# Earlier warm-up products, an input scale without a clip, and moved floors and fillers in a one-core Perceiver layer

### Which function is being tuned?

```python
def _act_quant(x):
    scale = 127.0 / jnp.clip(jnp.max(jnp.abs(x), axis=-1, keepdims=True), 1e-05)
    xq = jnp.clip(jnp.round(x * scale), -128.0, 127.0) / scale
    return x + jax.lax.stop_gradient(xq - x)
def _bitlinear(x, w):
    return jnp.einsum('bsi,oi->bso', _act_quant(x), _weight_quant(w))   # weights to -1, 0, 1 times a mean
...
gate = jax.nn.silu(_bitlinear(x, w_gate))
up = _bitlinear(x, w_up)
return _bitlinear(gate * up, w_down)
...
# x is (2, 256, 256); attention is causal, so 256 of the 4096 context rows matter
x = x + cross_attention(_layernorm(x), ctx_1024)      # 16 heads of 16
x = x + self_attention(_layernorm(x))                 # one score matrix over 1024 columns
x = x + ffn(_layernorm(x))                            # 256 -> 1024 -> 256
```

### What was edited?

The row's absolute maximum `xabs` is no longer multiplied by `rstd` and clipped on VectorE. The scale becomes `max(-127/xabs, rcap)`, with `rcap = -127/1e-5 * rstd` from GpSimd; both are negative, so this is the smaller of two scales in size. GpSimd multiplies `xabs * rstd` itself and clips within the multiplications that make the gate and up scales. The hidden floors of tiles 2 and 3 are computed together, behind the rounding of hidden tile 0. The warm-up becomes ten products of ones with ones, which wait for one constant instead of four. Three filler products change place, and the down product of tile 1 is split around the turn of tile 2 (down of tile 2 was already in halves).

```diff
 @block.gpsimd
+            pool.memset(ones32[:], 1.0).then_inc(consts, 1)
             pool.memset(ident32[:], 0.0).then_inc(ident_zero, 1)
             pool.memset(mask16[:], 0.0).then_inc(ident_zero, 1)
-            pool.memset(ones32[:], 1.0).then_inc(consts, 1)
...
-            def input_scales(tiles):
+            def gate_scale(tiles):
                 at = slice(tiles[0], tiles[-1] + 1)
                 pool.wait_ge(wthr_done, 1)
-                pool.wait_ge(xclip_done, tiles[-1] + 1)
-                pool.tensor_scalar(gscale[:, at], xclip[:, at], wmean127[:, 0:1], None, ALU.mult).then_inc(gu_scale, len(tiles))
-                pool_mark(pool.tensor_scalar(uscale[:, at], xclip[:, at], wmean127[:, 1:2], None, ALU.mult))
+                pool.wait_ge(xabs_done, tiles[-1] + 1)
+                pool_mark(pool.tensor_tensor(xmax[:, at], xabs[:, at], rstd[:, at], ALU.mult))
+                pool.tensor_scalar(gscale[:, at], xmax[:, at], QEPS, wmean127[:, 0:1], ALU.max, ALU.mult).then_inc(gu_scale, len(tiles))
+
+            def hidden_floor(tiles):
+                at = slice(tiles[0], tiles[-1] + 1)
+                pool_mark(pool.tensor_scalar(uscale[:, at], xmax[:, at], QEPS, wmean127[:, 1:2], ALU.max, ALU.mult))
                 pool_mark(pool.tensor_tensor(urec[:, at], uscale[:, at], mone[:, at], ALU.pow))
                 pool.tensor_scalar(hfloor[:, at], urec[:, at], QEPS / QMAX, None, ALU.mult).then_inc(hfloor_done, len(tiles))
+
+            def scale_cap(tiles, at):
+                cols = slice(tiles[0], tiles[-1] + 1)
+                pool.wait_ge(rstd_done, at)
+                pool.tensor_scalar(rcap[:, cols], rstd[:, cols], -QMAX / QEPS, None, ALU.mult).then_inc(rcap_done, len(tiles))
...
-            input_scales(range(0, QT))
+            scale_cap(range(0, QT), 5)
+            gate_scale(range(0, QT))
+            hidden_floor(range(0, QT))
             for r in range(QT, NT):
                 pool.wait_ge(moments_done, 2 * NT + r + 1)
                 rstd_of([r])
+                scale_cap([r], 6 + r - QT)
             for r in range(QT, NT):
-                input_scales([r])
+                gate_scale([r])
...
             h_pool_mult(0)
             h_round(0)
+            hidden_floor(range(QT, NT))
             h_round(1)
 @block.tensor
-                    mm(bank(i, P), ident32[:], ones32[:], start=True, stop=True)
+                    mm(bank(i, P), ones32[:], ones32[:], start=True, stop=True)
...
-            pe.wait_ge(consts, 4)
-            keep_warm(8, 0)
+            pe.wait_ge(consts, 1)
+            keep_warm(10, 0)
...
+            pe.wait_ge(consts, 4)
             xn_turn(0)
...
-            wqk(range(9, 11))
+            wqk(range(9, 12))
             l2_quad(1, 2)
             attn_turn(0)
-            wqk(range(11, 13))
+            wqk(range(12, 14))
             oproj(0)
-            wqk(range(13, 16))
+            wqk(range(14, 16))
...
             h_turn(1)
-            down(1)
+            down(1, 0)
             h_turn(2)
+            down(1, 1)
             down(2, 0)
 @block.vector
             def q_abs(r):
                 dve.wait_ge(xcen_done, r + 1)
-                mark(dve.tensor_reduce(xabs[:, r:r + 1], xcen[:, r, :], AX, ALU.max, apply_absolute_value=True))
-                return marked()
-
-            def q_clip(tiles, at, n):
-                dve.wait_ge(rstd_done, at + 1)
-                settle(n)
-                for r in tiles:
-                    dve.tensor_scalar(xclip[:, r:r + 1], xabs[:, r:r + 1], rstd[:, r:r + 1], QEPS, ALU.mult, ALU.max)\
-                        .then_inc(xclip_done, 1)
+                dve.tensor_reduce(xabs[:, r:r + 1], xcen[:, r, :], AX, ALU.max, apply_absolute_value=True).then_inc(xabs_done, 1)
 
             def q_scale(tiles):
                 at = slice(tiles[0], tiles[-1] + 1)
-                dve.wait_ge(xclip_done, tiles[-1] + 1)
-                step(dve.reciprocal(xrec[:, at], xclip[:, at]))
-                dve.scalar_tensor_tensor(out=xqs[:, at], in0=rstd[:, at], scalar=-QMAX, in1=xrec[:, at],
-                                         op0=ALU.mult, op1=ALU.mult).then_inc(xqs_done, len(tiles))
+                dve.wait_ge(xabs_done, tiles[-1] + 1)
+                step(dve.reciprocal(xrec[:, at], xabs[:, at]))
+                dve.wait_ge(rcap_done, tiles[-1] + 1)
+                dve.scalar_tensor_tensor(out=xqs[:, at], in0=xrec[:, at], scalar=-QMAX, in1=rcap[:, at],
+                                         op0=ALU.mult, op1=ALU.max).then_inc(xqs_done, len(tiles))
...
```

More of the change, by code:

```diff
@@ L179, in perceiver_layer @@
         xabs = sb("xabs", [P, NT])
-        xclip = sb("xclip", [P, NT])
+        rcap = sb("rcap", [P, NT])
+        xmax = sb("xmax", [P, NT])
         xrec = sb("xrec", [P, NT])
@@ L259, in perceiver_layer @@
         xqs_done = sem("xqs_done")
-        xclip_done, gu_scale = sem("xclip_done"), sem("gu_scale")
+        xabs_done, rcap_done, gu_scale = sem("xabs_done"), sem("rcap_done"), sem("gu_scale")
         hfloor_done, oscale_done = sem("hfloor_done"), sem("oscale_done")
@@ L1376, in layer_norm3_and_quantise @@
                 ln_moments(b, m)
-                n = q_abs(NT - 2)
-                q_clip(a, 5, n)
+                q_abs(NT - 2)
                 q_scale(a)
-                n = q_abs(NT - 1)
-                q_clip(b, 6, n)
+                q_abs(NT - 1)
                 q_scale(b)
@@ L1468, in _ @@
             for r in tiles:
-                n = q_abs(r)
+                q_abs(r)
             maxima2(3)
-            q_clip(tiles, 4, n)
             q_scale(tiles)
```

### What does the profiler show before the change?

One profiled execution on the slowest core, in us unless ns is written; L12 is line 12 of the kernel. 1 busy time (PEld: TensorE's weight loads), 2 busy tenths in 40 slices (PEclk: granted clock), 3 DMA queues, 4 the chain that ended last, 5 costly groups with the idle time before them and its releaser, 6 DMA issues.

```text
span 102.5 us, 2008 instructions
## 1 busy us (share of the span) xinstructions
PE 93.0 (91%) x774; PEld 66.5 (65%) x774; DVE 67.5 (66%) x147; ACT 51.7 (50%) x103; POOL 33.6 (33%) x68
## 2 busy tenths in 40 slices
PE   0999998997999999999999999999999889779690
PEld 0988843762875667768686689788878544334460
DVE  2257239967799969123996608575047788999981
ACT  0907750231444642827454130996526789965630
POOL 7550307100263333536095000002002527944520
PEclk9999999999999999999999999999999999999999
DMA  1999999999810000000000000000000000000014
GB/s 46 308 340 412 404 304 415 391 372 414 339 48 6 0 0 0 6 0 0 3 6 0 0 0 0 10 0 0 0 0 0 0 3 0 0 0 0 0 56 155
DMA packets 5201, 10.35 MB, mean 101 GB/s; under 512 B 456, under 2 KB 4040, under 8 KB 4680
## 3 DMA queue, kind: packets, MB, share of 16 engines
q1 hardware_dynamic: 4376, 9.44, 24.9%
q10 hardware_dynamic: 816, 0.79, 2.2%
HBM read 9.70 MB, written 0.52 MB: 100 GB/s over the span
## 4 chain that ended last, share of the span: by engine, by line
PE 79%; DVE 8%; ACT 7%; issue 2%; POOL 1%; POOLq 0%; DVEq 0%
PE ps L737 14%; PE ps L684 7%; PE ps L826 6%; PE ps L874 6%; PE ps L696 5%; PE ps L1043 4%; PE ps L989 4%; PE ps L681 4%; PE ps L909 4%; PE ps L729 4%; DVE negmax L1246 4%; PE ps L716 3%; PE ps L927 3%; PE ps L768 3%; PE ps L938 3%; PE ps L757 2%
## 5 line engine op out<-in xcount | busy, mean ns | idle before, releaser
L1246 DVE TENSOR_REDUCE negmax<-ps 128x4 f32<-128x1024 f32 (+1 forms) x12 | 14.1, 1218 | 5.0 <-PE ps L768 5.0
L391 POOL TENSOR_TENSOR rstd<-vareps,mhalf 128x2 f32<-128x2 f32 (+1 forms) x7 | 4.6, 663 | 29.1 <-DVE vareps L1200 29.1
L422 POOL TENSOR_SCALAR_AFFINE_SELECT probs_region<-probs_region 128x256 f32<-128x256 f32 x16 | 8.1, 517 | 10.8 <-ACT probs_region L535 10.2
L535 ACT ACTIVATE probs_region<-ps 128x512 f32<-128x512 f32 x16 | 8.5, 602 | 5.1 <-PE ps L826 5.1
L737 PE MATMUL ps<-wqk_region 128*128 128x256 f32 x32 | 9.5, 404 | 0.1
L989 PE MATMUL ps<-tern,xq_t 128*128 128x512 bf16 x32 | 7.6, 380 | 1.5 <-ACT xq_t L578 1.5
L826 PE MATMUL ps<-q_region,k_region 32*128 32x256 f32 (+1 forms) x128 | 8.5, 325 | 0.0
L737 PE MATMUL ps<-wvo_region 128*128 128x256 f32 x32 | 7.9, 386 | 0.0
L737 PEld LDWEIGHTS ps<-wqk_region 128*128 128x128 f32 x32 | 5.3, 189 | 1.9 <-issue 1.3
L826 PEld LDWEIGHTS ps<-q_region,k_region 32*128 32x128 f32 x128 | 6.3, 186 | 0.2
L737 PEld LDWEIGHTS ps<-wvo_region 128*128 128x128 f32 x32 | 5.8, 190 | 1.0 <-issue 0.4
(11 more groups left out here) (146 smaller groups left out, 210.9 us busy)
## 6 DMA issues: line engine op xcount, KB each, us to landing
wqk_region<-w_q SPq DMA_DIRECT2D x1, 1024.0 KB, 8.0
wqk_region<-w_k SPq DMA_DIRECT2D x1, 1024.0 KB, 10.1
wg_sb<-wg_t SPq DMA_DIRECT2D x1, 1024.0 KB, 12.6
wu_sb<-wu_t SPq DMA_DIRECT2D x1, 1024.0 KB, 14.7
wd_sb<-wd_t SPq DMA_DIRECT2D x1, 1024.0 KB, 17.1
wvo_region<-w_v SPq DMA_DIRECT2D x1, 1024.0 KB, 10.2
wvo_region<-wo_t SPq DMA_DIRECT2D x1, 1024.0 KB, 12.0
out<-q_region SPq DMA_DIRECT2D x4, 128.0 KB, 1.7
```

What stands on the lines that cost most here:

```text
L422: pool.affine_select(out=diag, in_=diag, compare_op=ALU.is_ge, fill=0.0, base=0, pattern=[[0, HJ if unit[0] else PAR], [1, P]], channel_mu ...
L535: act.activation(l2_probs(b, L2_UNITS[b][n]), l2_bank(b, n), ACT.Exp, scale=X_SCALE)\
L1246: dve.tensor_reduce(dst, l1_keys(b, u), AX, ALU.max, negate=True).then_inc(l1_drained, 1)
```

### How fast was the old version?

| what | value |
|---|---|
| time, median of 3 | 104.21 us (104.0 to 104.35) |
| the profiled execution | 104.35 us, span 102.5 us |
| TensorE (PE) busy | 93.0 us, 91% |
| VectorE (DVE) busy | 67.5 us, 66% |
| ScalarE (ACT) busy | 51.7 us, 50% |
| GpSimd (POOL) busy | 33.6 us, 33% |
| share of the chain that ended last | PE 79%, DVE 8%, ACT 7%, issue 2%, POOL 1% |
| TensorE idle in front of the down products | 1.1 us, ended by ScalarE's copies |

### What was expected?

TensorE was taken to bound the kernel, busy 91% of the span with 79% of the chain of waits. 104.21 less 0.8 (start), 0.2 (middle) and 0.25 (tail) was given as 102.95 us; predicted 102.9 us, range 102.2 to 103.9.

### Faster or slower?

The kernel now needs 0.56% less time.

The changed kernel takes 103.5 us beside 104.06 us for the kernel before, medians of 18 runs each: the ratio is 0.9944 (95% interval 0.9921 to 0.9966), by which the gain is 0.58 us (0.35 to 0.82). The profiled execution took 103.47 us with a span of 101.7 us, beside 104.35 and 102.5. Ratios leave out executions more than 1.5% above the fastest of their kernel.

The account below looks back on a forecast made before the run.

Parts of the forecast that it names:

- The tail: Feed-forward end: clips leave VectorE, first hidden product 0.35 us earlier, about 0.25 us left after GpSimd's product at the second maximum.
- The floors: Feed-forward part, GpSimd: hidden floors fit behind rounding 0, ending at 92.4 us, before rounding 1's old start at 92.74 us.
- The way to slower: Clock rises when it did; two-tile floors on GpSimd outlast the second scale's wait, later roundings 0.3 us later: 104.6 us; slower 0.04.
- The fillers: Middle: TensorE waits 0.33 us for tile 1's normalised attention; one more filler product covers it, gaining 0.2 us.
- The start: Kernel start: warm-up begins 1.3 us earlier, projection some 0.25 us earlier, full speed sooner; 0.8 us counted, reaching the end.
- The second context half: Kernel start: this input transfer lands at about 7.9 us and stops some of the gain from earlier full speed.

### Why was the prediction right, and where its start was not?

**The cause of the measured gain.** The change made the kernel 0.58 us faster (103.5 for 104.06 us, ratio 0.9944, interval 0.9921 to 0.9966). Of that, 0.35 us has its cause in two places and shows in every trace of a kernel that has the edits. In the tail, 0.24 us come from the input scale without clips on VectorE and the moved floors (0.16 us), and from the split of tile 1's down product (0.08 us). In the middle, 0.11 us come from the moved filler products. Eight traces, of the kernel before, of the changed one twice and of five kernels between them, agree on it. From the first scores of the cross-attention to the maximum of self-attention's third tile the time is 65.28 to 65.30 us with the old fillers and 65.18 us with the new, and from there to the last output 21.34 us before and 21.08 to 21.10 us after. The rest, some 0.2 us, is left for the start, and the runs do not settle it. The new start alone gave no gain (ratio 1.0003, 0.9975 to 1.0031). The changed kernel with the old start gave 0.9979 (0.9944 to 1.0013), against 0.994 (0.9908 to 0.9971) for the changed kernel beside it. Counted over every kernel that was run, 7 executions in 52 with the new start and its ten products took 105 us or more, and 3 in 94 with the old start. The counts are small and the cause was seen in one trace only, so this is not shown to be the start's doing, but it lends the new start no support.

**Direction and range.** 102.9 us was forecast, with a range of 102.2 to 103.9 us. The measured 103.5 us lies in it, on the side of the forecast, with about half of the gain of 1.25 us that was summed up (104.21 less 1.25 is 102.96 us, not 102.95). The range holds it by its width: 0.8 us of the 1.25 us were counted for the start, whose reasoning did not hold. Without that term the forecast would have been 103.76 us.

**The tail: right, in size too.** (Tiles are counted from 0; a turn is a transpose on TensorE, down the last product of a tile.) The forecast was 0.25 us: the clips leave VectorE, the first hidden product comes 0.35 us earlier, and GpSimd's product takes part of that back at the second maximum. Measured are 0.44 us at the first product, 0.25 us at the second maximum, and 0.24 us at the end. The scale and the floors alone brought 0.16 us. Their lead of 0.24 us at the last rounding then met TensorE, whose down of tile 1 stood whole before turn 2. Splitting that product released the other 0.08 us, because turn 2 then starts when GpSimd's rounding 2 is done. The clips were not tried without the move of the floors, so the 0.16 us are of both.

**The floors: right for the end, not for the rounding behind them.** They were to end at 92.4 us, before rounding 1 was wanted at 92.74 us. They ended at 91.91 us; the whole part runs 0.63 us earlier in this trace, so that is 92.54 us on the clock of the forecast. The rounding itself was wanted earlier too, as its scale was ready at 91.76 us, and it started at 92.01 us. Before the change it started 0.10 us behind its scale, so the floors cost it some 0.15 us, which did not reach the end: GpSimd then idled 0.85 us again ahead of rounding 2, until VectorE had the scale. The way to slower did not come.

**The fillers: half.** 0.2 us were taken from an idle time of 0.33 us in front of a weight load. The weight load began at 49.34 us, while the products before it ran until 49.40 us, so such an idle time is in part covered. On the chain the turns became only 0.10 us shorter (0.59 for 0.69 us); the whole stretch gained 0.11 us.

**The start: the step that failed.** The forecast counted 0.8 us, reasoning from one trace: the K projection (the first real work of TensorE) starts 0.25 us earlier, and warm-up products that begin 1.3 us earlier bring the full rate earlier as well. In the first pair of traces this looked half true, 0.53 us at the first scores of the cross-attention. But the kernel before happened to be traced in a late start: four slow records in the projection (634 ns and more, for 379 ns), the full rate from about 7.8 us. Two other traces with the same old warm-up show at most a slow first record, and first scores at 12.50 and 12.81 us instead of 13.32 us; the new start gave 12.36, 12.79, 13.07 and 14.90 us. The moment at which the rate doubles differs between executions of one program by more than the 1.28 us of head start (in the changed kernel it was about 6.6 us in one and about 10.5 us in the other), and so does what the head start is worth. The Trainium skill, in TensorE: Matmul & The Clock Gate, Part 1: The HAM clock gate (the "warmup" mystery), says of such a start: "the window is free-running, so the same kernel measures 6, 11, or 14 cold-MMs depending on the HAM phase at kernel start" (HAM is the block that gates the clock, cold-MMs are products at the lower rate). The traces agree that the count varies: of the projection's twelve records, one execution of the changed kernel ran one slowly (3.13 us in all) and another nearly all (4.92 us). Taken into the sum, that rule makes the start's term a spread, and not a fixed 0.8 us.

**What stops the start was named wrongly too.** The second context half, forecast as the stop at 7.9 us, stood in no chain. What stood there is the first half, and the input rows, which VectorE has to normalise. With the new start the first half let the projection begin at 5.71 to 6.37 us, although the ten products ended at about 5.4 to 5.7 us; with the old start its first record began at 5.90 to 6.01 us. So the projection did not start 0.25 us earlier, and in the first pair of traces it started 0.11 us later. VectorE began on the input rows at 4.36 us in the trace of the kernel before, but at 5.11 to 6.22 us in the others; with rows that landed at 5.68 us the turn started at 9.01 us, though the projection had run fast.

**The warm-up itself is needed.** With three products instead of ten the kernel took 105.99 us, ratio 1.0178 (1.0123 to 1.0233), with records of 634 ns instead of 379 ns through the first part of the projection. Ten do not secure the fast projection: in the execution of the changed kernel that ran nearly all of it slowly the first scores started at 14.90 us, and at 14.40 us in the traced one with three.

### What carries over to other kernels?

Cut a trace at edges that every execution has, and compare the stretches between them: in this kernel the middle and the tail repeat to 0.02 us and show gains of 0.1 us that whole runs can't, while the start moves by over 1 us between executions of one program. A gain in the start that is read from one trace of each kernel must be seen in a second trace of the same kernel, or in many runs, before it is counted. When a chain on one engine is shortened in the tail, look at once for what the next engine is doing at the new time: here half of a product had to step aside for the last third of the gain.

### What did the runs show of the hardware?

- The distance of TensorE's records halved, and so its rate doubled, at about 7.8 us in one execution with the old start and at about 6.1 us in another, with the same work at the same times from 2.3 us on; the profile's row of granted clock shows full speed (9) over the first slices of both, and only the distance of the records (0.43 or 0.21 us) shows the difference.
- In one execution of the changed kernel TensorE was idle for 0.69 us between warm-up and projection, and nearly the whole projection ran slowly; in an execution of the same kernel with down of tile 1 whole, it was idle for 0.60 us and ran fast. Whether such a hole has a part in it is open; a longer warm-up that closes it was not tried.
- The landing of the first context half, issued at 1.60 us, moved between 5.57 us (new start alone) and 6.39 us (three products), and a transfer that no change touched so shifted the first scores by tenths of a microsecond.
